# Two-directional state-space scans on one core: state updates placed ahead of a unit's second segment sums, output products behind its own tokens

### What is the reference?

```python
def _ssd(xh, dt, A, Bm, Cm):                  # chunked scan
    xdt = xh * dt[..., None]
    dA = dt * A
    ...
    Lmat = jnp.exp(_segsum(dAc.transpose(0, 1, 3, 2)))
    Y_diag = jnp.einsum('bcln,bcsn,bchls,bcshp->bclhp', Cc, Bc, Lmat, xc)
    states = jnp.einsum('bcln,bclh,bclhp->bchpn', Bc, decay_st, xc)
    def step(carry, inp):
        st, dec = inp
        new = st + carry * dec[:, :, None, None]
        return (new, carry)
    _, prev = jax.lax.scan(step, init, ...)
    Y_off = jnp.einsum('bcln,bchpn,bclh->bclhp', Cc, prev, jnp.exp(Acs))
    return (Y_diag + Y_off).reshape(b, l, h, p)

def _mamba3(x, in_proj, conv_w, conv_b, A_log, dt_bias, D, norm_w, out_proj):
    ...
    y = _ssd(xh, dt, A, Bm, Cm) + xh * D[None, None, :, None]
    yg = y.reshape(b, l, D_INNER) * jax.nn.silu(z)
    yn = yg * jax.lax.rsqrt(jnp.mean(yg * yg, -1, keepdims=True) + EPS) * norm_w
    return yn @ out_proj
```

### What was edited?

On TensorE the first half's `updates` move ahead of the second half's segment sums, and `own_tokens` of the first half ahead of `finish`. On VectorE the first half's `next_states` move ahead of the second half's `step_weights` and, in finishing units, of `scale_output`. No instruction is added or removed.

```diff
--- before.py
+++ after.py
@@ -1314,11 +1314,11 @@
                     transpose_scaled_c(w)
                     if norm_at(w) is not None:
                         ln_mean(norm_at(w))
+                    updates(w, 0)
                     seg(w, 1)
+                    own_tokens(w, 0)
                     if finished_at(w) is not None:
                         finish(finished_at(w))
-                    updates(w, 0)
-                    own_tokens(w, 0)
                     if ahead:
                         transpose_bc(v)
                     from_state(w, 0)
@@ -1625,10 +1625,10 @@
                         low_part(v)
                     if norm_at(w) is not None:
                         ln_centre(norm_at(w))
+                    next_states(w, 0)
                     step_weights(w, 1)
                     if finished_at(w) is not None:
                         scale_output(finished_at(w))
-                    next_states(w, 0)
                     gate(w, 0)
                     next_states(w, 1)
                     if w % UNITS_M == 2 and w // UNITS_M + 1 < PAIRS:
```

### Where does the old version spend its time?

The page is one execution under the profiler, slowest core; times in us unless marked ns, Lnnn a source line. Parts: engine busy times, 40 slices in busy tenths (PEclk is TensorE's granted clock), DMA queues, the critical chain, the costliest instruction groups (busy, mean ns, idle before and its releaser), DMA issues. The chain is left out here.

```text
span 2512.9 us, 50428 instructions
## 1 busy us (share of the span) xinstructions
PE 2373.8 (94%) x20744; PEld 1401.4 (56%) x20744; DVE 1625.3 (65%) x2114; ACT 1297.1 (52%) x2024; POOL 1769.0 (70%) x1095
## 2 busy tenths in 40 slices
PE   6989999999999999999999969999999999998698
PEld 3544545445444445454454447777777777777232
DVE  5776666666666766766666446766667666676477
ACT  3545555555555555455555536565665656654221
POOL 3767777777777777777777837777777777776132
PEclk9999999999999999999999979999999999999799
DMA  4000000000000000000000000000000000000021
GB/s 112 1 9 1 1 9 1 1 10 1 9 1 1 9 1 1 9 1 1 9 1 1 1 14 2 10 10 2 10 2 10 10 2 10 2 10 2 17 51 43
DMA packets 8788, 25.29 MB, mean 10 GB/s; under 512 B 1776, under 2 KB 1776, under 8 KB 8560
## 3 DMA queue, kind: packets, MB, share of 16 engines
q1 hardware_dynamic: 8272, 20.75, 3.4%
q10 hardware_dynamic: 288, 1.32, 0.2%
HBM read 11.57 MB, written 4.19 MB: 6 GB/s over the span
## 5 line engine op out<-in xcount | busy, mean ns | idle before, releaser
L436 POOL TENSOR_TENSOR sums<-sums,prob 128x1024 f32<-128x1024 f32 x384 | 921.2, 2399 | 259.7 <-ACT prob L467 228.9
L570 DVE TENSOR_REDUCE half_max<-rows 128x2 f32<-128x1024 f32 x508 | 621.9, 1224 | 360.4 <-PE rows L781 359.2
L467 ACT ACTIVATE prob<-scores 128x1024 f32<-128x1024 f32 x512 | 497.6, 1024 | 410.1 <-PE scores L805 403.0
L820 PE MATMUL o_acc<-prob,v_keys 128*64 128x512 f32 x2048 | 486.0, 595 | 0.0
L1667 POOL TENSOR_TENSOR da_mask<-consts,da_high 128x512 fp32r<-128x512 f32 x256 | 303.9, 1187 | 227.3 <-DVE da_low L1494 131.0
L1667 POOL TENSOR_TENSOR da_mask<-consts,da_low 128x512 fp32r<-128x512 f32 x256 | 294.7, 1151 | 0.0
L820 PEld LDWEIGHTS o_acc<-prob,v_keys 128*64 128x64 f32 x2048 | 142.1, 137 | 254.5 <-issue 227.9
L781 PE MATMUL rows<-k_hi,q_hi 64*128 64x512 f32 x1016 | 232.5, 454 | 21.1 <-DVE half_max L570 20.8
L781 PEld LDWEIGHTS rows<-k_hi,q_hi 64*128 64x128 f32 x1016 | 95.6, 184 | 211.9 <-issue 149.2
L436 POOL TENSOR_TENSOR sums<-prob 128x1024 f32<-128x1024 f32 x64 | 151.6, 2369 | 84.6 <-ACT prob L467 84.6
L1532 DVE TENSOR_TENSOR weights<-bank,g 128x512 f32<-128x512 f32 x256 | 159.3, 684 | 72.2 <-ACT bank L1406 69.5
(11 more groups left out here) (238 smaller groups left out, 3696.1 us busy)
## 6 DMA issues: line engine op xcount, KB each, us to landing
taps<-taps SPq DMA_DIRECT2D x16, 256.0 KB, 2.9
X<-in_x_dram SPq DMA_DIRECT2D x6, 512.0 KB, 11.5
h_cond<-in_L_conv_q_cond_dram SPq DMA_DIRECT2D x16, 128.0 KB, 2.7
x_swap<-X SPq DMA_DIRECT2D x16, 128.0 KB, 2.4
out_dram<-X SPq DMA_DIRECT2D x16, 128.0 KB, 2.4
out_dram<-y_swap SPq DMA_DIRECT2D x16, 128.0 KB, 2.4
X<-in_x_dram SPq DMA_DIRECT2D x4, 256.0 KB, 4.4
h_cond<-in_L_conv_k_a_cond_dram SPq DMA_DIRECT2D x8, 128.0 KB, 2.7
```

The lines of the kernel that those rows point to most:

```text
L436: pool.tensor_tensor(sums[:, u % 2, :, :], so_far, prob[:, t % RING, :, :], ALU.add).then_inc(s_sum, 1)
L467: act.activation(prob[:, t % RING, :, :], scores[t % 2][:, :, :], ACT.Exp, scale=float(C) ** -0.5).then_inc(s_exp, 1)
L570: dve.tensor_reduce(half_max[:, u % 2, :, i // 2, i % 2], rows_at(p, r)[:, :, :], AX_X, ALU.max).then_inc(s_rows_free, 1)
L820: mm = pe.matmul(o_acc[head_rows(x), :], v_keys[:, 1 - m, b, h * C:(h + 1) * C], prob[:, t % RING, x, :], start=(b == 0), stop=(b == STEPS ...
```

### How long did it take before?

| what | value |
|---|---|
| median of 3 runs | 2518.32 us (2517.84 to 2521.8) |
| profiled execution, its own time | 2514.9 us |
| its span in the trace | 2512.9 us |
| mean granted TensorE clock | 0.981 of full speed |
| TensorE busy (matmul) | 2373.8 us, 94% |
| VectorE busy | 1625.3 us, 65% |
| ScalarE busy | 1297.1 us, 52% |
| GpSimd busy | 1769.0 us, 70% |

### What was predicted before the run?

TensorE was taken as the engine the others wait for in the scan stage; 16 us from 15 finishing units and 19 us from 17 others, about 34 us less in sum, gave 2484 us, between 2474 and 2503.

### Did it help?

The kernel now needs 1.2% less time.

The changed kernel takes 2489.23 us (median of 4 runs, 2486.49 to 2490.3) against 2518.29 us before (median of 4 runs, 2517.84 to 2521.8): a ratio of 0.988, 95% interval 0.9863 to 0.9897, or 29 us less.

What follows compares the result with a forecast made beforehand.

Steps and rivals of the forecast that it cites:

- Units that finish nothing: Scan stage, 17 units: states ready before TensorE's products save 0.87 us idle and an estimated 0.25 us more each, 19 us.
- Units that finish a direction: Scan stage, 15 finishing units: updates and own tokens fill TensorE's gap before the output products, 1.05 us each, 16 us.
- a rest of 0.25 us: Finishing units: the moved output products still meet a rest of their wait for the step weights, some 0.25 us.
- The bank wait: Finishing units: TensorE's output products wait for the step weights to free a bank, about 0.94 us in each of 15.
- 0.36 of the 1.3 us: Finishing units: 0.36 us that TensorE's loads idle at the start, counted into the 1.05 us gain.
- all other chains hang on TensorE's order and move forward with it: Masks on GpSimd and exponentials on ScalarE, among all other chains, move forward with TensorE's order; no size of its own.
- The rival: Finishing units: weights 1.1 us later delay output products, scaling and gate; 1 us in 15 units, 2533 us; slower 0.04.

### Why was the prediction right on the whole and wrong in its parts?

The forecast was 2484 us, 34 us less; measured were 2489.23 us, 29 us less. **The main cause:** VectorE now chains a half's states ahead of the other half's step weights, so TensorE's products from those states find them ready. Before, TensorE waited for the first state in 14 of the stage's units, 12.9 us in all, and was then paced by the others; after, it doesn't wait there at all. With the new order in the 17 units that finish no direction alone, the kernel took 2496.05 us, 21.3 us less. Two further kernels have the same order on TensorE (segment sums, updates, own tokens, output products) and differ only in where VectorE makes the first half's states: behind the step weights and the scaling the kernel took 2530.31 us, ahead of them 2486.81 us.

The total came nearer than its parts. The units that finish nothing gave 21 us where 19 were forecast, and those that finish a direction about 8 us where 16 were; the two errors partly cancel.

Point by point (a unit's time runs from its first projection product to that of the next; of the four units of a pair of images the first and the third finish a direction):

- *Units that finish nothing: 1.1 us in each of 17, the wait for the first state and the pacing by the others.* The mechanism was right, and the sum a little low, 21 us for 19: the fourth unit of a pair went from 23.42 to 22.35 us, 1.07 us less; the second from 27.22 to 25.70 us, 1.52 us less, since its segment sums had also waited 0.23 us for VectorE to centre the next pair's images, and the updates in front of them now cover that. VectorE's new order alone is worth more than 1.1 us: with the updates put back behind the segment sums, where TensorE has its old order in these units, the fourth is 1.36 us and the second 1.32 us shorter than before. The updates' new place then costs the fourth 0.29 us and helps the second by 0.20 us.
- *Units that finish a direction: 1.05 us in each of 15, from 1.3 us of idle time less a rest of 0.25 us.* This term was mis-sized: 0.73 us in the first unit of a pair and 0.20 us in the third. The bank wait itself went fully, with no rest: the four output products take 3.58 us where they took 4.74 us. But 0.36 of the 1.3 us, time in which TensorE's weight loads idle, was counted as gone and is not: the loads now idle 0.36 us ahead of the own tokens. Two costs that the sum left out stand against the term as well.
- *The first left-out cost: updates between two groups of full-width products.* The sum moved the updates as if their place cost nothing. With the updates put back behind the segment sums, next to the own tokens, the first and fourth units lose another 0.28 and 0.29 us; the stretch from the scaled C to the first own token is 4.03 instead of 4.34 us with the same instructions. The first unit then gains 26.74 - 25.73 = 1.01 us in all. That this is nearly the 1.05 us forecast is in part luck: it is 1.16 us on the output products less what one further change of tile shape costs (from the narrow own tokens to the output products), and not 1.3 less 0.25.
- *The second: all other chains hang on TensorE's order and move forward with it.* One does not. In the third unit VectorE writes the next pair's taps, a DMA copies them, and the projection needs the copy. VectorE reached this write 0.72 us earlier in the unit, but there it ran beside GpSimd's scaled x: the two writes took 3.18 us, before 2.46 us, and ended at the same place, 25.55 us into the unit. So the copy came no earlier. Before, the projection came 3.18 us behind the copy's start; now it waits for the copy and comes 2.97 us behind it, and those 0.21 us are all that the unit gained. With the write moved directly behind the step weights this unit fell from 27.30 to 26.78 us, and the kernel took 2486.33 us. With the updates put back, the write started another 0.29 us earlier and took 3.47 us, ending at 25.55 us again. So it is the lengthening that holds the copy: with its old 2.46 us the write would have ended 0.72 us earlier (an estimate), more than the 0.52 us that were lost. That GpSimd's product is what lengthens it rests on the two running at the same time; no run took that product away.
- *The rival: the weights come 1.1 us later, so products, scaling and gate end later, 2533 us.* Its first half happened: in the finishing unit the weights start 1.05 us later in the unit and the scaling 1.3 us later. But the gate behind them comes 0.7 us earlier, for the states no longer stand between scaling and gate. Moving the output products alone, without the states, shows a case like the rival's: VectorE idles 2.57 us for the scaling, the states stand behind it, and the kernel took 2530.31 us, 12.9 us more than before. The output products' move pays only together with that of the states; the states moved in finishing units with the output products left in place was not run.

On the first cost, the updates between full-width products (128*128) are narrow ones (128*32), and the stretch is longer on both sides of them, by 0.18 and 0.12 us. The Trainium skill, page "TensorEngine Tiling (Array Packing)", section "Key Properties", states: "Mode switching requires drain: Changing tiling mode (not just tile) drains the TensorE". The 0.28 us that two such changes fewer gave back agree with it, though no run changed the shape alone.

On the second, the Trainium skill, page "GPSIMD Engine Reference", section "1. Specifications", says that GpSimd shares its SBUF interfaces with VectorE and contends with VectorE instructions that have two SBUF inputs. The write of the taps is such an instruction, and one of them took up to 1.93 us beside GpSimd's product against 1.22 us at the median: the trace agrees.

### What carries over to other kernels?

Where one engine serves two consumers in program order, put first the short work that another engine meets first (here 1.6 us of states ahead of 2.5 us of weights); and move the late work (the output products) only together with whatever stands behind its result on the next engine. When a wait is filled with other products, count the changes of tile shape that the filler brings. When a stage moves forward, list the chains that leave the main engine (here write, copy by DMA, projection) and check each for what it will run beside.

### What did the runs show of the hardware that was not expected?

Thirty-two small update products, 0.46 us in the timeline, cost 0.28 us more per unit between two groups of full-width products than next to other narrow ones. VectorE's write of 64x1024 elements from two SBUF tiles lasted 1.22 us at the median, up to 1.93 us beside GpSimd's product of 128x1024, and up to 2.22 us where it started earlier still beside it: begun 1.06 or 0.78 us behind the product's start, it ended at the same place, 1.1 us behind the product's end. Beside GpSimd's masks both sides stretched, the mask products from 1.04 to 2.02 us.
